# A last projection three tiles behind its wide products, with a third buffer of its transposed operand

**Profile.** The page is one execution under the profiler, slowest core; times in us unless marked ns, Lnnn a source line. Parts: engine busy times, 40 slices in busy tenths (PEclk is TensorE's granted clock), DMA queues, the critical chain, the costliest instruction groups (busy, mean ns, idle before and its releaser), DMA issues.

```text
span 289.4 us, 6280 instructions
## 1 busy us (share of the span) xinstructions
PE 253.8 (88%) x1558; PEld 195.5 (68%) x1558; DVE 187.3 (65%) x786; ACT 156.9 (54%) x365; POOL 172.2 (60%) x212
## 2 busy tenths in 40 slices
PE   7668989998999998748999999999999999997740
PEld 7446677766777686646777777777777777776710
DVE  3978988786878877445545555545556888862360
ACT  2225848686765757453555555555555567674031
POOL 3532277777776866767656656556555688885040
PEclk9999999999999999788999999999999999999995
DMA  6994021212212123654223223222216863220732
GB/s 198 353 361 82 0 75 40 78 35 88 64 60 66 55 76 112 157 134 116 66 82 80 73 77 82 71 80 83 73 42 195 226 166 106 71 74 9 219 108 73
DMA packets 42658, 30.43 MB, mean 105 GB/s; under 512 B 4824, under 2 KB 39262, under 8 KB 42624
## 3 DMA queue, kind: packets, MB, share of 16 engines
q1 hardware_dynamic: 38080, 21.56, 27.4%
q0 software_dynamic: 4544, 8.47, 9.1%
HBM read 15.35 MB, written 13.47 MB: 100 GB/s over the span
## 4 chain that ended last, share of the span: by engine, by line
PE 45%; issue 4%; DMA 3%; POOL 2%; ACT 2%; DVE 1%; SPq 1%; ACTq 0%; POOLq 0%; DVEq 0%
PE bank L1215 15%; PE bank L1126 6%; PE bank L1127 6%; PE bank L1128 6%; PE bank L1204 5%; PE bank L1105 3%; DMA rows<-ys_dram 2%; POOL ys_dram L422 2%; SPq L289 1%; PE bank L1090 1%; ACT x_all L522 1%; DMA ys_dram<-ysb,xin 1%; PE bank L1243 1%; ACT rows L461 1%; PE bank L1067 1%
## 5 line engine op out<-in xcount | busy, mean ns | idle before, releaser
L422 POOL DMA_INDIRECT ys_dram<-ysb,xin x78 | 78.0, 1000 | 45.4 <-issue 24.0
L370 POOL DMA_INDIRECT xs_dram<-rows,pos x64 | 65.1, 1017 | 29.3 <-issue 17.8
L851 DVE TENSOR_TENSOR hid_r<-bank,silu_r 128x256 f32<-128x256 f32 x78 | 33.0, 422 | 42.5 <-ACT silu_r L513 42.5
L1215 PEld LDWEIGHTS bank<-w_raw,hT 128*128 128x128 f32 x312 | 40.7, 190 | 28.2 <-issue 28.1
L1215 PE MATMUL bank<-w_raw,hT 128*128 x312 | 54.9, 298 | 1.5 <-ACT hT L446 1.5
L354 POOL TENSOR_TENSOR rstd<-vareps,neg_half 128x4 f32<-128x4 f32 x24 | 25.5, 1062 | 34.3 <-DVE vareps L559 16.8
L446 ACT ACTIVATE hT<-bank 128x256 f32<-128x256 f32 x78 | 29.9, 384 | 22.1 <-PE bank L1204 21.1
L1126 PE MATMUL bank<-w_hi,xt_hi 128*128 x78 | 37.7, 484 | 4.6 <-issue 3.8
L513 ACT ACTIVATE silu_r<-bank 128x256 f32<-128x256 f32 x78 | 29.9, 383 | 19.6 <-PE bank L1128 19.6
L1127 PE MATMUL bank<-w_hi,xt_lo 128*128 x78 | 30.8, 395 | 0.0
L1128 PE MATMUL bank<-w_lo,xt_hi 128*128 x78 | 30.7, 393 | 0.0
(11 more groups left out here) (162 smaller groups left out, 483.3 us busy)
## 6 DMA issues: line engine op xcount, KB each, us to landing
xin<-xs_dram SPq DMA_DIRECT2D x78, 65.0 KB, 2.0
rows<-ys_dram SPq DMA_DIRECT2D x16, 256.0 KB, 4.1
w_raw<-experts_in SPq DMA_DIRECT2D x9, 384.0 KB, 7.1
x_all<-x_in SPq DMA_DIRECT2D x8, 256.0 KB, 5.8
rows<-rows SPq DMA_DIRECT2D x8, 256.0 KB, 2.8
out<-x_all SPq DMA_DIRECT2D x7, 256.0 KB
ys_dram<-ysb,xin POOLq DMA_INDIRECT x78, 2.7
xs_dram<-pad_rows SPq DMA_DIRECT2D x16, 65.0 KB, 3.3
```

Source lines behind the costliest of these rows:

```text
L370: pool.indirect_dma_start(xs_dram[group_of(a)][:, :], bass.IndirectOffsetOnAxis(pos[a % 2][:, c, k:k + 1], 0), rows[k][:, g, :], None).the ...
L422: pool.indirect_dma_start(ys_dram[:, :], bass.IndirectOffsetOnAxis(xin[j % XR][:, IDX:IDX + 1].bitcast(U32), 0), ysb[j % YR][:, :], None, ...
L851: dve.tensor_tensor(hid_r[j % 2][:, :], r_gu[j % 3][:, H:GU], silu_r[j % 2][:, :], ALU.mult).then_inc(rhid_done, 1)
L1215: last = pe.matmul(r_y[j % 2][:, 0:D], hT[j % 2][:, h * P:(h + 1) * P], wd, start=h == 0, stop=h == HH - 1)
```

**Starting point.**

| | before |
|---|---|
| time, median of 3 runs | 293.27 us (291.65 to 295.78) |
| profiled execution: its own time | 291.1 us |
| profiled execution: span | 289.4 us |
| PE busy | 253.8 us (88%) |
| POOL busy | 172.2 us (60%) |
| DVE busy | 187.3 us (65%) |
| ACT busy | 156.9 us (54%) |
| mean granted TensorE clock | 0.975 |

**Task.**

```python
logits = einsum('td,ed->te', xf, w_router)
topw, topi = top_k(softmax(logits), 2);  topw = topw / sum(topw)
shared = einsum('th,dh->td', silu(xf @ sg.T) * (xf @ su.T), sd)
h1 = silu(einsum('td,ehd->teh', xf, Wg))       # H = 256, D = 128, E = 8
h2 = einsum('td,ehd->teh', xf, Wu)
eo = einsum('teh,edh->ted', h1 * h2, Wd)       # the last projection
out = layernorm(xf + einsum('te,ted->td', comb, eo) + shared)
```

**Change tried.** The last projection of a tile is asked for one step later: in step j that of tile j-3. VectorE's weighting goes with it, the loop has one step more, and hT has three buffers instead of two, so that ScalarE's copy of tile j waits for the projection of tile j-3. The PSUM buffers (two for the transposes, two for the projection) are as they were.

```diff
-        hT = [sb(f"hT{i}", [P, H]) for i in range(2)]
+        hT = [sb(f"hT{i}", [P, H]) for i in range(3)]
...
             def copy_hT(j):
-                if j >= 2:
-                    act.wait_ge(ry_done, j - 1)
-                copy(hT[j % 2][:, :], r_hT[j % 2][:, 0:H], hT_done, j + 1, hT_copied)
+                if j >= 3:
+                    act.wait_ge(ry_done, j - 2)
+                copy(hT[j % 3][:, :], r_hT[j % 2][:, 0:H], hT_done, j + 1, hT_copied)
...
-            for j in range(NT + 2):
+            for j in range(NT + 3):
                 if j < NT:
                     routed_product(j)
...
-                if j >= 2:
-                    weighted(j - 2)
+                if j >= 3:
+                    weighted(j - 3)
...
-                    last = pe.matmul(r_y[j % 2][:, 0:D], hT[j % 2][:, h * P:(h + 1) * P], wd, start=h == 0, stop=h == HH - 1)
+                    last = pe.matmul(r_y[j % 2][:, 0:D], hT[j % 3][:, h * P:(h + 1) * P], wd, start=h == 0, stop=h == HH - 1)
...
-            for j in range(NT + 2):
+            for j in range(NT + 3):
                 if 0 < j < NT:
                     routed_up(j, experts[j])
...
-                if j >= 2:
-                    routed_down(j - 2, experts[j - 2])
+                if j >= 3:
+                    routed_down(j - 3, experts[j - 3])
```

**Predicted.** TensorE was taken to bound the routed loop at 1.67 us a tile. Terms of -8.2, +1.5 and +1 us sum to -5.7, of which 5.2 was kept: 288.1 us, range 284.5 to 293.5 us for 8 cases of 10.

**After the run.**

| | before | after |
|---|---|---|
| time, median | 294.44 us (4 runs, 291.65 to 295.78) | 284.20 us (4 runs, 282.34 to 286.81) |
| profiled execution: its own time | 291.1 us | 282.34 us |
| profiled execution: span | 289.4 us | 280.6 us |
| PE busy | 253.8 us | 243.1 us |
| PEld busy | 195.5 us | 202.7 us |

The ratio compares fast runs with fast runs, so the slow one of the four after (286.81 us) is left out of it. The two profiled executions differ by 8.8 us, 1.4 us less than the medians.

The account below looks back on a forecast made before the run.

Parts of the forecast that it names:

- the right wait: In the routed loop, TensorE's last projection waits for ScalarE's copy of hT, its weight load idle 0.35 us before each.
- The forecast's rival: The sequencer, not the copy, holds the projection: nothing gained, the tile of delay and a stall stay, 295.5 us.
- the size of the gain per tile: Routed loop on TensorE: late start and weight load together give back 0.15 us a tile.
- late start: The last projection starts 0.07 us late at the mean idle of 0.35 us; the change can give that back.
- weight load: The last projection's first weight load hides behind nothing; the change can give back most of its 0.13 us.
- the quarter of 0.52 us: Length read for the last projection's first weight load, given as 0.13 us.
- the one that stopped the gain after 55 tiles: Four GpSimd scatters with an inverse root take 6.68 us, as much as TensorE; only about 55 of 78 tiles pay: -8.2 us.
- The tile of delay at the start: The GpSimd scatters, which set the end, all start one tile later: +1.5 us.
- The stall at the first sum: The first two result loads come a tile later in VectorE's order, which may stall its sum by 1 us.
- address work on TensorE: TensorE's address work may hold the weight load too, so 5.2 of the 5.7 us gain was kept.

**Why the prediction named the right wait and forecast too small a gain.**

**The main cause of the measured gain is that the last projection no longer waits for a copy made in the same stretch of work.** It brought the routed loop from 1.665 to 1.476 us a tile. Before, ScalarE's copy ended only 0.06 us before TensorE was free (256.89 and 256.95 us in one step), and TensorE took another 0.15 us from the copy's end to the weight load, so the projection came late and its load could not run ahead of it. The forecast named this wait, and three runs show it. The changed kernel with only the old wait put back (each projection waiting for the next tile's copy) went from 284.2 to 297.4 us, with the weight load idle 0.35 us before each projection as in the kernel before. The third buffer alone left the time at 293.4 us. Moving the projection to the end of the step, with two buffers and two tiles of depth, gave the copy the same slack and took 282.2 us. The forecast's rival, that the sequencer and not the copy held the projection, falls with the first of these runs: it changes a wait and no address work. (The 295.5 us given for that rival is 0.3 us less than its own two terms, 1.5 and 1 us, put on 293.27.)

Two steps of the forecast failed.

**The first is the size of the gain per tile: 0.15 us forecast, 0.19 us measured** (79.90 to 70.83 us over the first 48 tiles). The forecast added 0.07 us of late start and some 0.08 us of weight load. Over the steps from 150 to 210 us the time from the transposes of the hidden values to the next last projection, in which the copy is made, fell from 1.02 to 0.92 us, so the wait was worth 0.09 to 0.10 us. The forecast measured the lateness against the wide product just ahead, which saw 0.08 us of it (0.31 to 0.23). In some steps the wide products began a little late themselves, and the wait for the copy covered that too. The time from the last projection to the next transpose fell from 0.54 to 0.44 us: 0.10 us for the hidden load. A single load lasts 0.19 us (186 to 192 ns) and not the quarter of 0.52 us that was read; about half of it was saved.

The Trainium skill, "TensorE: Matmul & The Clock Gate", section "Architectural detail: the array is 16× 32×32, not 1× 128×128", says that TensorE's queue is a partial reorder window that can pull weight loads ahead of matmuls in flight. The trace agrees: with the copy long landed, the projection's load starts at 181.89 us, 0.01 us after the wide product ahead of it, and with the wait in place the load sat idle first in all 36 tiles between 150 and 210 us.

**The second is the one that stopped the gain after 55 tiles**: that four scatters with an inverse root take GpSimd 6.68 us, as much as TensorE, so that a faster TensorE would only wait there. The forecast had nothing from that stretch; 2.0 us came from it. The 6.68 us was not GpSimd's floor. It was TensorE's pace of four tiles, and GpSimd's instructions filled it only because one scatter and the inverse root of each such set began while VectorE made a sum and so took 1.24 and 1.24 us instead of 0.98 and 1.05. With those sums cut to a few columns, in the kernel before, the instructions were short, GpSimd waited up to 0.74 us for weightings, and the four still took 6.72 us. In the kernel after, GpSimd runs with at most 0.31 us between its instructions, and only one set of four meets a sum near its start: the sets take 6.14, 6.66, 6.21 and 6.15 us. Had the sums kept meeting all of them, some 1.5 us of the gain would be gone (an estimate from 6.66 against the other three). That they did not is timing that nobody planned. A floor was there too, but lower than read, and it took back part of the gain: VectorE's last weighting ended 13.1 us earlier (264.38 to 251.24) and the last scatter started only 10.3 us earlier, 3.6 us behind it.

The smaller terms. The tile of delay at the start was forecast at 1.5 us and measured 1.14: the first scatter came 1.57 us later, but 0.43 of that is a later start of the loop in that execution. The stall at the first sum was right in kind (VectorE waited 1.27 us for loaded results); its cost is worked out and not isolated by a run, about 0.7 us instead of 1: eight tiles at 0.19 us should have saved 1.5 us there, and 0.8 came. At the very end 1.5 us was added that the forecast did not have. TensorE stood idle for 4.55 us before the last sums instead of 1.47, the granted clock was 0.53 (the 1.2 GHz level for nearly all of it), and the sums' matmuls took 878 ns instead of 592 on the median. With 18 more dummy matmuls in the gap they took 592 again. The backlog of scatters, which stood between the end of TensorE's work and the last loads, lengthened the gap, but it is not the only way to it: with the third buffer alone, and no backlog, the gap was 2.18 us, the clock 0.62 and the stage as long (25.85 us). How much of the 1.5 us belongs to the change stays open.

Summed over the profiled executions: +1.57 - 10.6 (56 tiles at 0.19) + 0.7 - 2.0 + 1.5 = -8.8 us, where the forecast had +1.5 - 8.2 + 1 = -5.7, and kept 5.2. The 0.5 us taken off for address work on TensorE was not needed. The missing 3.6 us is thus 2.4 from the gain per tile, 2.0 from the stretch taken to be GpSimd's, 0.3 from the stall and 0.5 from what was kept back, less 1.5 at the end and 0.1 at the start.

**What to carry to other kernels.**

Where a matmul follows a copy that ends close to the moment when TensorE gets free, the cost is more than the visible lateness: the weight load loses its chance to run under the matmul before it, here 0.1 us of a 1.67 us step. Look first for a place later in the same step, since a reordering got here what a third buffer and another tile of depth got. And when two engines show the same period, that is no sign that both are at their floor: look at what is between the one's instructions, and whether some of them are longer than their fellows. The real floor tells how much of a gain upstream will reach the end.

**What the runs showed of the hardware.**

- GpSimd's instructions that begin during a VectorE sum of two SBUF inputs (0.68 us) take longer, the more so the more of the sum is left. With 0.20 us of it left a scatter took 1.06 us instead of 0.98, with 0.39 left 1.24, with 0.63 left 1.48; an inverse root took 1.24 to 1.25 us instead of 1.05. Scatters under way when a sum began kept 0.98 to 0.99 us. With the sums cut to 4 of 128 columns all were at the short value. The Trainium skill, "SBUF — State Buffer", section "Who interferes with whom", says that a VectorE instruction with two SBUF inputs contends with a GpSimd instruction that reads SBUF; the traces agree.
- From the end of ScalarE's copy to the weight load that waited for it, TensorE took 0.14 to 0.15 us in each of 35 steps of the kernel before.
- After idle gaps of 1.45 and 1.47 us TensorE's granted clock was 1.00, after one of 2.18 us 0.62, after 4.55 us 0.53 and after 5.01 and 5.20 us 0.50, each over the first 2 to 4 us of the sums behind the gap. It also fell to 0.79 on the mean during 8.3 us of dense dummy matmuls in one execution, behind idle times of 0.98 and 0.44 us; behind the same idle times (0.96 and 0.45 us) it stayed at 1.00 in the kernel after. What made that difference isn't shown.
